# Ten transposed score blocks ahead of the spread of the routes, in a cross-attention and routed-FFN kernel

## Chip, core and metric

One Trainium2 chip, one of its cores. The metric is device microseconds (us) of one execution; a kernel's time is the median of its runs. TensorE is called PE, VectorE DVE, ScalarE ACT, GpSimd POOL, SyncE SP.

## What is computed

Eight batches of 256 tokens by 512 features. The reference, cut to its two halves:

```
def _L0_xattn_ref(q, k, v, q_norm_w, k_norm_w, w_out):       # 16 heads, 4 KV heads, head size 32
    q = _rms_norm(q, q_norm_w); k = _rms_norm(k, k_norm_w)
    q = q * cos + _rotate_half(q) * sin                       # k likewise
    scores = jnp.einsum('bgnqd,bgkd->bgnqk', qg, k) * scale
    scores = jnp.where(causal, scores, -1e+30)
    attn = jax.nn.softmax(scores, axis=-1)
    out = jnp.einsum('bgnqk,bgkd->bgnqd', attn, v)
    return out @ w_out.T
def _L0_ffn_ref(x, A, B, W, bias):                            # 64 adapters of rank 16, top 4
    vecs = jnp.einsum('arh,bsh->bsar', A, x)
    arrows = jnp.linalg.norm(vecs, axis=-1)
    _, idx = jax.lax.top_k(arrows, TOPK)
    routes = jax.nn.one_hot(idx, 64, dtype=x.dtype).sum(-2) / TOPK
    v = jnp.einsum('bsa,bsar->bsr', routes, vecs)
    delta = jnp.einsum('bsa,ajr,bsr->bsj', routes, B, v)
    return jnp.einsum('bsh,jh->bsj', x, W) + bias + delta
x = x + tanh(g_xattn) * _L0_xattn_ref(_layernorm(x), ctx, ctx, ...)
x = x + tanh(g_ffn) * _L0_ffn_ref(_layernorm(x), A, B, W, bias)
```

## The kernel before, in words

The program is a software pipeline over batches, written by hand as one program per engine; every engine runs its own program strictly in its written order and waits on semaphores. A step i works on up to three batches: A (attention of batch i), F (the FFN of batch i-1) and N (queries and keys of batch i+1). `run` (L300) makes ten steps: two that fill the pipeline, the second of them step 0 ("ANX", attention of batch 0 beside the last weight splits), then steps 1 to 5 in a loop ("FANX") and steps 6 ("FAN"), 7 ("FA") and 8 ("F"). Steps 1 to 7 hold both A and F.

A step's 256 tokens are two query tiles of 128. `scores_T(u)` (L497) makes one transposed block of scores, 128 keys by 4 heads x 128 queries, in one matmul. Blocks st0 to st3 are tile 0 (one for each KV head g); st4 to st11 are tile 1, for each g first the diagonal block of keys and then the full one (`tile_of`, L279). `exponentials(u)` (L685) on ACT takes block u from PSUM to SBUF. POOL masks the eight diagonal blocks (L1113, in the order st0 to st3, st4, st6, st8, st10), each after the exponential of its own block; it waits on the count of exponentials done (1 to 4, then 5, 7, 9, 11). `attend(0)` and `attend(1)` (L523, matmuls at L536) are the row sums and the values product of tile 0, `attend(2)` and `attend(3)` those of tile 1: attend(2) waits for all eight masks and all twelve exponentials.

The routes: DVE picks the top four (`route`, L865, ending with L882), PE transposes the choice (`mask_transposed`, L507), ACT copies it out (L730), PE spreads it with eight matmuls into four banks (`mask_spread`, L514, matmuls L519), and ACT copies the four banks to SBUF (L741, semaphore `spread_ready`). DVE then runs `choose` (L886): four multiplies of the adapter vectors by the spread routes (L892, each waits for its own copy), then three adds in a tree (L897, L899, L901), which end with `vsum_ready`. Behind it DVE has, in this order, the softmax quotients of the two tiles (`inverse_sums` L905, `quotient` L919, `quotient_lo`), the low parts of the next queries and keys, the routed products u_hi and u_lo (`spread_v`, L937), and `residual` (L958), which makes the normalised input of the FFN for tile 0 and tile 1 (L975). PE's transposes of that input (`y_transposed`, L423, matmuls L427) wait for it; they stand inside `delta` (L577), between the two halves of the work on token tile 1.

Order on PE in a step with A and F: sixteen blocks of untransposed scores for the maxima (L442) between four groups of adapter vectors, norms, st0 to st3, two products of `base` (the FFN's dense part, L485), `mask_transposed`, st4 and st5, four products of `base`, `mask_spread`, three products of `base`, st6 to st11, attend(0), attend(1), three transposes of the next queries and keys (L565), attend(2), attend(3), `chosen_sum` (L554), the output projection (`project`, L568), `delta`.

PSUM: six banks are handed out in rotation along the list `UNITS`; a unit's bank is its place in that list modulo 6 (`bank_of`, L66), and `take` (L402) makes PE wait until the reader of the bank's last unit is done. So the list must follow PE's order, and a new order gives new banks and new waits.

Of the kernel before, what the change touches and what calls it, by code (L numbers as in the profile page):

```python
# [46 lines left out]
def _unit_order():  # L47
    u = []
    for v in range(4):
        u += [("A", "scores", 4 * v + k) for k in range(4)] + [("F", "vecs", v)]  # L50
    u += [("A", "maxT", 0), ("F", "ssq", 0), ("F", "normT", 0)]
    u += [("A", "st", n) for n in range(4)]
    u += [("F", "maskT", 0)] + [("A", "st", n) for n in range(4, 6)]
    u += [("F", "spread", v) for v in range(4)] + [("A", "st", n) for n in range(6, 12)]
    u += [("A", "pv", 0), ("A", "pv", 1), ("N", "qkT", 0), ("N", "qkT", 1), ("N", "qkT", 2)]
    u += [("A", "pv", 2), ("A", "pv", 3), ("F", "vsum", 0)]

    u += [("A", "yT", 0), ("A", "yT", 1), ("A", "proj", 0), ("A", "proj", 1)]
    return u


UNITS = _unit_order()
PLACE = {(kind, n): at for at, (_, kind, n) in enumerate(UNITS)}

# [18 lines left out]
def build(nc, a):  # L83
    ctx = ExitStack()
    with ctx:
        def sb(name, shape, dt=F32):
            return ctx.enter_context(nc.sbuf_tensor(name, [P, *shape], dt))
# [72 lines left out]
        spread = sb("spread", [ROUTES, SEQ], BF16)  # L160
# [48 lines left out]
        def wait(eng, name, batch, done=None):  # L209

            eng.wait_ge(S[name], PER[name] * batch + (PER[name] if done is None else done))  # L211
# [67 lines left out]
        def tile_of(u):  # L279

            return (u, 0, 0) if u < KV else ((u - KV) // 2, 1 - (u - KV) % 2, 1)
# [118 lines left out]
        def _(pe):  # L400
            def step(i, here, before):
                def take(kind, n, implied=None):  # L402


                    held = held_before(kind, n, here, before)
                    if held:
                        stage_, k, m, ago = held
                        name, count = READ[k](m)
                        if name != implied:
                            wait(pe, name, i + AHEAD[stage_] - ago, count)  # L410
                    return bank(kind, n)
# [9 lines left out]
                f, n = i - 1, i + 1  # L421
# [75 lines left out]
                def scores_T(u):  # L497

                    if u == 0:
                        wait(pe, "shift_stacked", i)  # L500
                    ps = take("st", u)
                    g, kb, t = tile_of(u)
                    nc.tensor.matmul(ps[:, :], k_stack[0:SHIFT_ROW + 1, g, kb * P:(kb + 1) * P],  # L503
                                     q_stack[0:SHIFT_ROW + 1, g * GROUP:(g + 1) * GROUP, t * P:(t + 1) * P],
                                     start=True, stop=True).then_inc(S["st_done"], 1)
# [17 lines left out]
                def attend(u):  # L523

                    t, with_values = u // 2, u % 2
                    if u == 0:
                        wait(pe, "values_loaded", i)
                    if not with_values:
                        wait(pe, "masked", i, 4 * (t + 1))
                        wait(pe, "exp_done", i, (4, 12)[t])  # L530
                    ps = take("pv", u)
                    for kb in range(t + 1):
                        for g in range(KV):
                            pr = probs1[:, g, kb, :] if t else probs0[:, g, :]
                            l = values[:, kb, g * HD:(g + 1) * HD] if with_values else ones[:, :]
                            ins = nc.tensor.matmul(ps[g * HD:(g + 1) * HD, :], l, pr, start=(kb == 0),  # L536
                                                   stop=(kb == t), skip_group_check=True)
                    ins.then_inc(S["pv_done"], 1)
# [18 lines left out]
                def qk_transposed(u):  # L557
                    if u < TILES:
                        wait(pe, "q_roped", n, u + 1)
                    else:  # L560
                        wait(pe, "k_roped", n)
                    ps = take("qkT", u)
                    for c in range(CHUNKS if u < TILES else TILES):
                        src = roped[:, u, c * P:(c + 1) * P] if u < TILES else k_rope[:, c, :]
                        ins = nc.tensor.transpose(ps[:, c * P:(c + 1) * P], src, ident)  # L565
                    ins.then_inc(S["qkT_done"], 1)
# [32 lines left out]
                F, A, N = "F" in here, "A" in here, "N" in here  # L599
# [20 lines left out]
                    base(1, 3, 5 if A else 3)  # L620
                    mask_transposed()
                if A:
                    for u in range(4, 6):
                        scores_T(u)
                if F:
                    base(1, 5 if A else 3, 9 if A else 5)
# [3 lines left out]
                        base(1, 9, 12)  # L630
                if A and not F:

                    for u in range(6, 10):
                        scores_T(u)
                    attend(0)
                    for u in range(10, 12):
                        scores_T(u)
                    attend(1)
                    for u in range(3):
                        qk_transposed(u)  # L640
                elif N and not F:
                    for u in range(3):
                        qk_transposed(u)
                elif A:
                    for u in range(6, 12):
                        scores_T(u)
                    attend(0)
                    attend(1)
# [21 lines left out]
                elif A:  # L670
                    both_y_transposed()

            run(pe, step)


        @block.scalar
        def _(act):
# [4 lines left out]
            def step(i, here, before):  # L682
                f, n = i - 1, i + 1

                def exponentials(u):  # L685
                    g, kb, t = tile_of(u)
                    to = probs1[:, g, kb, :] if t else probs0[:, g, :]
                    wait(act, "st_done", i, u + 1)
                    nc.scalar.activation(to, bank("st", u)[:, :], ACT.Exp).then_inc(S["exp_done"], 1)  # L689
# [43 lines left out]
                    for c in (4, 5, 6):  # L733
                        wait_split(act, c)
                if "A" in here:
                    for u in range(4, 6):
                        exponentials(u)
                if "F" in here:
                    for v in range(4):
# [2 lines left out]
                                       bank("spread", v)[:, :].rearrange("p (k t) -> p k t", k=2)  # L742
                                       ).then_inc(S["spread_ready"], 1)
                if "A" in here:
                    for u in range(6, 12):
                        exponentials(u)
                if here == "ANX":
                    split_hi(8)
# [26 lines left out]
                if "A" in here:  # L775
                    quotient_hi(1)
                    for t in range(TILES):
# [3 lines left out]
                                       ).then_inc(S["yT_hi_ready"], 1)  # L781

            run(act, step)


# [414 lines left out]
```

## Time and profile before

| | |
|---|---|
| median of 3 runs | 492.94 us (492.85 to 493.71) |
| the profiled execution | 493.81 us, span 492.1 us |
| granted TensorE clock, mean | 0.989 |
| PE busy | 431.2 us (88%) |
| DVE busy | 389.6 us (79%) |
| ACT busy | 153.0 us (31%) |
| POOL busy | 119.1 us (24%) |

The span runs from the first to the last instruction of the profiled execution; its time is 1.7 us longer than that. Busy shares are means over steps that alternate between engines, so the bound is read from one step's order of events and not from these shares. In timeline rows the columns are: start (us from the span's start), us from the first start to the last end of the merged instructions, engine, line, operation, output<-inputs, shapes, count, and in brackets the engine's idle time before and what released it. Consecutive instructions of an engine overlap a little in such rows.

### The profile page before, as it was taken

To read this page: it belongs to the slowest core of one execution; us is meant where nothing else is said; L and a number is where in the kernel's file an instruction comes from. 1 tells how busy PE (TensorE), PEld (TensorE's weight loads), DVE (VectorE), ACT (ScalarE), POOL (GpSimd) and SP (SyncE) were. 2 spreads that over 40 slices of the span, in tenths; PEclk is the share of its full clock that TensorE was granted. 3 is DMA by queue.
4 is the path that set the end of the run, shared out by engine and by line. 5 is a ranking of instruction groups with operands and counts; after the bars stand their busy time and mean duration, and the time that the engine had idled before them with its cause. 6 is when DMAs were issued, how large, how long until landed. Compare 5 with 4: busy or idle time off the path is not lost. (4 is left out here: it accounts for less than half of the span.)

```text
span 492.1 us, 8506 instructions
## 1 busy us (share of the span) xinstructions
PE 431.2 (88%) x2678; PEld 333.8 (68%) x2678; DVE 389.6 (79%) x1129; ACT 153.0 (31%) x295; POOL 119.1 (24%) x128
## 2 busy tenths in 40 slices
PE   0256769999899989999899989998999989899997
PEld 0143238857796579758886679757984889567875
DVE  6979988879896989789996989698987964595062
ACT  0443421371027301460137102640137013610320
POOL 4475652050113112130305012220205020500100
PEclk9999897999999999999999999999999999999999
DMA  6775253012511152104311252105300341000001
GB/s 220 295 175 217 88 131 97 3 55 59 147 52 55 24 130 101 55 0 107 106 44 53 56 129 71 55 3 134 120 3 1 85 131 44 2 2 30 14 1 43
DMA packets 23445, 38.59 MB, mean 78 GB/s; under 512 B 4672, under 2 KB 11968, under 8 KB 23424
## 3 DMA queue, kind: packets, MB, share of 16 engines
q1 hardware_dynamic: 21888, 33.74, 24.7%
q10 hardware_dynamic: 1152, 4.19, 2.2%
q0 software_dynamic: 384, 0.39, 0.4%
q8 instruction: 11, 0.18, 0.2%
q14 instruction: 10, 0.08, 0.1%
HBM read 18.25 MB, written 4.19 MB: 46 GB/s over the span
## 5 line engine op out<-in xcount | busy, mean ns | idle before, releaser
L1113 POOL TENSOR_SCALAR_AFFINE_SELECT probs<-probs 128x512 f32<-128x512 f32 x64 | 53.2, 862 | 129.0 <-ACT probs L689 128.9
L861 DVE CUSTOM_DVE_ANT_0 probs<-bank,const 128x128 f32<-128x128 f32 (+1 forms) x256 | 74.5, 352 | 9.9 <-PE bank L442 8.4
L689 ACT ACTIVATE probs<-bank 128x512 f32<-128x512 f32 x96 | 50.9, 676 | 25.1 <-PE bank L503 25.1
L713 ACT ACTIVATE probs<-bank 128x512 f32<-128x512 f32 x32 | 19.1, 597 | 119.0 <-PE bank L416 119.0
L442 PE MATMUL bank<-k_stack,q_stack 96*128 96x256 f32 x256 | 40.7, 307 | 7.6 <-PEq L438 6.6
L442 PEld LDWEIGHTS bank<-k_stack,q_stack 96*128 96x128 f32 x256 | 37.1, 209 | 9.6 <-PEq L438 7.6
L416 PE MATMUL bank<-yT_hi,w_a_hi 128*128 128x256 f32 x256 | 42.1, 287 | 0.5 <-DVE maxima L861 0.2
L416 PE MATMUL bank<-yT_hi,w_a_lo 128*128 128x256 f32 x256 | 41.5, 285 | 0.0
L416 PE MATMUL bank<-yT_lo,w_a_hi 128*128 128x256 f32 x256 | 41.2, 283 | 0.0
L1122 POOL TENSOR_TENSOR r_rms<-r_rms,minus_half 128x1 f32<-128x1 f32 x16 | 8.8, 548 | 125.2 <-DVE r_rms L972 125.2
L779 ACT CAST yT_hi<-bank 128x512 fp32r<-128x512 f32 x16 | 9.4, 586 | 93.9 <-PE bank L427 93.9
L892 DVE TENSOR_TENSOR vecs<-vecs,spread 128x512 f32<-128x512 f32 x32 | 20.0, 686 | 23.4 <-ACT spread L741 23.4
L416 PEld LDWEIGHTS bank<-yT_hi,w_a_hi 128*128 128x128 f32 x256 | 35.7, 193 | 1.5 <-DVE maxima L861 1.5
L416 PEld LDWEIGHTS bank<-yT_hi,w_a_lo 128*128 128x128 f32 x256 | 35.6, 193 | 0.0
L416 PEld LDWEIGHTS bank<-yT_lo,w_a_hi 128*128 128x128 f32 x256 | 35.4, 192 | 0.0
L416 PE MATMUL acc<-w_b_hi,u_hi 128*128 128x512 f32 x128 | 35.1, 396 | 0.1
L416 PE MATMUL acc<-w_b_lo,u_hi 128*128 128x512 f32 x128 | 34.3, 390 | 0.0
L503 PE MATMUL bank<-q_stack,k_stack 97*128 97x512 f32 x96 | 30.5, 440 | 3.3 <-DMA q_stack<-minus_max 2.8
L416 PE MATMUL acc<-w_b_hi,u_lo 128*128 128x512 f32 x128 | 31.8, 390 | 0.0
L536 PE MATMUL bank<-probs,ones 128*32 128x512 f32 x192 | 25.8, 642 | 6.1 <-POOL probs L1113 5.9
L1104 POOL TENSOR_TENSOR x_out<-x_res,gated_bias 128x1024 f32<-128x1024 f32 x8 | 20.3, 2535 | 36.1 <-DMA out<-x_out 20.2
L416 PEld LDWEIGHTS acc<-w_b_hi,u_lo 128*128 128x128 f32 x128 | 24.0, 188 | 5.4 <-DVE u_lo L942 0.3
(129 smaller groups left out, 829.6 us busy)
## 6 DMA issues: line engine op xcount, KB each, us to landing
q_stack<-vecs SPq DMA_DIRECT2D x96, 128.0 KB, 2.3
x_next<-in_x SPq DMA_DIRECT2D x8, 512.0 KB, 3.6
x_res<-in_x SPq DMA_DIRECT2D x8, 512.0 KB, 3.4
out<-x_out SPq DMA_DIRECT2D x16, 256.0 KB, 2.0
k_stack<-roped SPq DMA_DIRECT2D x84, 32.0 KB, 1.9
probs<-in_weights ACTq DMA_DIRECT2D x3, 512.0 KB, 8.6
ctx_next<-in_ctx SPq DMA_DIRECT2D x8, 128.0 KB, 3.3
in_yT<-in_weights ACTq DMA_DIRECT2D x2, 512.0 KB, 6.9
```

The source lines that it names most:

```text
L416: ins = nc.tensor.matmul(out, l, r, start=(first and k == 0), stop=(last and k == len(terms) - 1), skip_group_check=True)
L442: ins = nc.tensor.matmul(ps[:, k * SEQ:(k + 1) * SEQ], q_stack[0:SHIFT_ROW, h, t * P:(t + 1) * P], k_stack[0:SHIFT_ROW, h // GROUP, :], st ...
L503: nc.tensor.matmul(ps[:, :], k_stack[0:SHIFT_ROW + 1, g, kb * P:(kb + 1) * P], q_stack[0:SHIFT_ROW + 1, g * GROUP:(g + 1) * GROUP, t * P:( ...
L536: ins = nc.tensor.matmul(ps[g * HD:(g + 1) * HD, :], l, pr, start=(kb == 0), stop=(kb == t), skip_group_check=True)
L689: nc.scalar.activation(to, bank("st", u)[:, :], ACT.Exp).then_inc(S["exp_done"], 1)
L713: nc.scalar.activation(squares[:, 2 * v:2 * v + 2, :], ps, ACT.Square).then_inc(S["squared"], 1)
L779: nc.scalar.copy(yT_hi[:, :, t * P:(t + 1) * P], bank("yT", t)[:, :].rearrange("p (c q) -> p c q", c=CHUNKS)).then_inc(S["yT_hi_ready"], 1)
L861: dve.tensor_tensor_reduce(slot, ps[:, k * SEQ:k * SEQ + keys], mask[:, 2 * P - keys:2 * P], 1.0, LOWEST, ALU.add, ALU.max, maxima[:, t * ...
L892: dve.tensor_tensor(part, part, spread[:, 2 * v:2 * v + 2, :], ALU.mult).then_inc(S["picked"], 1)
L1104: pool.tensor_tensor(x_out[:, :, :], x_res[:, :, :], gated_bias[:, :].unsqueeze(1).broadcast_to([P, TILES, DIM]), ALU.add).then_inc(S["bia ...
L1113: pool.affine_select(out=block_, in_=block_, compare_op=ALU.is_ge, fill=0.0, base=0, pattern=[[0, GROUP], [1, P]], channel_multiplier=-1). ...
L1122: pool.tensor_tensor(r_rms[:, t:t + 1], r_rms[:, t:t + 1], minus_half[:, 0:1], ALU.pow).then_inc(S["y_rooted"], 1)
```

## The change

In steps with A and F, PE makes blocks st4 to st9 in a row behind `mask_transposed`, instead of st4 and st5 there and st6 to st9 behind the spread; only st10 and st11 remain behind it. ACT likewise runs the exponentials of st4 to st9 ahead of the four copies of the spread routes, and those of st10 and st11 behind them. `UNITS` follows, so that st6 to st11 and the four spread units take other banks. In the step without F (step 0) PE and ACT keep their order and only the banks change.

```diff
@@ -50,8 +50,8 @@
-    u += [("F", "maskT", 0)] + [("A", "st", n) for n in range(4, 6)]
-    u += [("F", "spread", v) for v in range(4)] + [("A", "st", n) for n in range(6, 12)]
+    u += [("F", "maskT", 0)] + [("A", "st", n) for n in range(4, 10)]
+    u += [("F", "spread", v) for v in range(4)] + [("A", "st", n) for n in range(10, 12)]
@@ -620,7 +620,7 @@
                 if A:
-                    for u in range(4, 6):
+                    for u in range(4, 10):
                         scores_T(u)
@@ -630,8 +630,6 @@
                 if A and not F:
 
-                    for u in range(6, 10):
-                        scores_T(u)
                     attend(0)
@@ -642,7 +640,7 @@
                 elif A:
-                    for u in range(6, 12):
+                    for u in range(10, 12):
                         scores_T(u)
@@ -733,7 +731,7 @@
                 if "A" in here:
-                    for u in range(4, 6):
+                    for u in range(4, 10):
                         exponentials(u)
@@ -742,7 +740,7 @@
                 if "A" in here:
-                    for u in range(6, 12):
+                    for u in range(10, 12):
                         exponentials(u)
```

## Rows read from the trace of the kernel before

**Rows 1.** Windows: stretch, us; PE, PEld, DVE, ACT, POOL busy; PEclk, DMA share, GB/s.

```profile
210.53:235.11 24.58, 22.50 (x128) 15.03 (x126) 22.47 (x36) 7.94 (x16) 4.71 (x5) 1.00 0.26 59
235.16:260.34 25.18, 25.14 (x184) 22.58 (x185) 23.61 (x99) 5.50 (x11) 3.69 (x2) 1.00 0.25 70
```

**Rows 2.** Timeline of ACT around the copies of the routes, step 3.

```profile
208.53 0.41 ACT L730 COPY chosenT<-bank 128x256 bf16<-128x256 bf16 x1
208.78 1.15 ACT L689 ACTIVATE probs<-bank 128x512 f32<-128x512 f32 x2
209.75 2.13 ACT L741 CAST spread<-bank 128x512 bf16<-128x512 f32 x4
211.65 3.18 ACT L689 ACTIVATE probs<-bank 128x512 f32<-128x512 f32 x6
214.05 0.78 ACT L689 ACTIVATE probs<-bank 128x512 f32<-128x512 f32 x1
...
260.34 2.07 ACT L689 ACTIVATE probs<-bank 128x512 f32<-128x512 f32 x4 [2.81 <-PE bank L503]
```

**Rows 3.** Timeline of DVE from the choice of routes on, step 3.

```profile
207.26 0.23 DVE L882 TENSOR_SCALAR chosen<-replaced 128x128 bf16<-128x128 f32 x1
210.53 2.50 DVE L892 TENSOR_TENSOR vecs<-vecs,spread 128x512 f32<-128x512 f32 x4 [3.04 <-ACT spread L741]
213.06 1.53 DVE L897 TENSOR_TENSOR vecs<-vecs 128x1024 f32<-128x1024 f32 x1
214.63 1.00 DVE L899 TENSOR_TENSOR vecs<-vecs 128x512 f32<-128x512 f32 x1
215.67 0.73 DVE L901 TENSOR_TENSOR ssqT<-vecs 128x256 f32<-128x256 f32 x1
216.32 0.70 DVE L911 STREAM_TRANSPOSE scratch<-bank 128x512 f32<-128x512 f32 x1
```

**Rows 4.** Timeline: the end of that work on DVE, and PE behind it.

```profile
234.56 0.54 DVE L975 TENSOR_SCALAR scratch<-x_res,r_aggr,r_rms 128x512 f32<-128x512 f32 x1 [0.66 <-POOL r_rms L1122]
...
235.16 0.66 PE L427 MATMUL bank<-const,scratch 128*128 128x128 f32 x4 [1.36 <-DVE scratch L975]
```

**Rows 5.** Waits view (us in total, times, longest); timeline row of step 7.

```profile
PE bank L427 <- DVE scratch L975: 12.7, 9, 2.2
...
448.86 0.66 PE L427 MATMUL bank<-const,scratch 128*128 128x128 f32 x4 [0.86 <-DVE scratch L975]
```

**Rows 6.** Timeline of PE, step 3: blocks, spread, attend(2); its wait over the span.

```profile
207.67 0.70 PE L503 MATMUL bank<-q_stack,k_stack 97*128 97x512 f32 x2
...
209.15 1.05 PE L519 MATMUL bank<-chosenT,expand 128*128 128x256 bf16 x8
...
216.36 1.92 PE L536 MATMUL bank<-probs,ones 128*32 128x512 f32 x16 [0.77 <-POOL probs L1113]
...
PE bank L536 <- POOL probs L1113: 5.9, 7, 1.6
```

**Rows 7.** Timeline of POOL's masks, step 3; last row: the middle one of three.

```profile
207.34 2.99 POOL L1113 TENSOR_SCALAR_AFFINE_SELECT probs<-probs 128x512 f32<-128x512 f32 x5 [15.81 <-ACT probs L689]
212.51 3.62 POOL L1113 TENSOR_SCALAR_AFFINE_SELECT probs<-probs 128x512 f32<-128x512 f32 x3 [2.18 <-ACT probs L689]
213.49 1.60 POOL L1113 TENSOR_SCALAR_AFFINE_SELECT probs<-probs 128x512 f32<-128x512 f32 x1
```

**Rows 8.** Timeline: DVE with POOL idle (two rows), and beside masks (step 0).

```profile
202.61 0.69 DVE L833 TENSOR_TENSOR roped<-roped,scratch 128x512 f32<-128x512 f32 x1
203.73 0.42 DVE L842 TENSOR_TENSOR k_rope<-k_norm,k_cos 128x256 f32<-128x256 f32 x1
...
47.96 1.00 DVE L833 TENSOR_TENSOR roped<-roped,scratch 128x512 f32<-128x512 f32 x1
```

**Rows 9.** Timeline of PE in step 0: block st6, and the transposes of the next keys.

```profile
46.86 2.13 PE L503 MATMUL bank<-q_stack,k_stack 97*128 97x512 f32 x4 [0.51 <-ACT probs L689]
...
56.90 0.44 PE L565 MATMUL bank<-const,k_rope 128*128 128x128 f32 x2 [3.19 <-DVE k_rope L848]
```

## The prediction

> **What bounds the kernel now.** I read one step from the steady middle, step 3, as a loop: which event has to wait for which, once round. Its period is 260.34 - 206.61 = 53.7 us, first exponential to first exponential. Call the normalised FFN input of token tile 1, which DVE writes at L975, y(1).
>
> From y(1) to the next step's first exponential, PE is the bound: busy for 25.14 of 25.18 us [rows 1]. From the first multiply of `choose` to y(1), DVE is: busy for 22.47 of 24.58 us, and what it idles there is the two round trips to POOL (0.66 us and its twin for tile 0) and short settling gaps [rows 1, 4]. The reader should see both ends of that stretch. At its end PE sits idle for 1.36 us until y(1) is there [rows 4]; this wait comes back nine times, 12.7 us in all, and step 7, which has no next queries to make, still has 0.86 us of it [rows 5]. At its beginning DVE has chosen the routes at 207.49 and then sits idle for 3.04 us until the first copy of the spread routes is done [rows 3]. Between the two stretches stands ACT, which from the first exponential on runs back to back to that copy: chosenT at 208.53, two exponentials from 208.78, the four copies from 209.75, six exponentials from 211.65 [rows 2]. So the loop is PE, then ACT up to the first copy, then DVE. Whatever stands ahead of the first copy on ACT is on it.
>
> **What the change moves.** On ACT, the exponentials of st6 to st9 go ahead of the copies. The sixth of today's group starts at 214.05 and the first at 211.65, so one takes 2.40 / 5 = 0.48 us [rows 2]; four are 1.92 us. The first copy starts at 209.75 + 1.92 = 211.67 and the first multiply on DVE at 210.53 + 1.92 = 212.45. Nothing hides this: DVE's queue has nothing ahead of `choose` that is left to do, and the softmax quotients, which are ready to run, are queued behind it. DVE's idle time before L892 grows from 3.0 to 5.0 us. **Term one: +1.92 us a step.**
>
> Does PE feed ACT in time? Blocks start some 0.3 us apart [rows 6]. Their new banks make st6, st7 and st8 wait for the exponentials of st1, st2 and st3, and st9 for the copy of chosenT, which ends at 208.94 [rows 2]; st9 is thus done near 209.5, and its exponential is due at 208.78 + 5 x 0.48 = 211.2. Four `base` products follow, which today fill most of the time from st5's end at 208.37 to the spread at 209.15 [rows 6], and the spread can run from about 210.3, against a first copy at 211.67. No cost; cover 1.3 us.
>
> **What POOL gives back.** Today the masks of st4, st6, st8 and st10 are strung out behind the copies, and the last three run from 212.51 to 216.13, on top of DVE's adds [rows 7]. Five masks with DVE idle take 2.99 us, about 0.6 each; these three take 3.62, the middle one 1.60 [rows 7]. DVE suffers too. An in-place fp32 operation of 128x512 takes 0.69 us with POOL idle and 1.00 beside masks [rows 8]; the add L899, of the same shape, takes 1.00. The add L901 takes 0.73, where a 128x256 operation takes 0.42 [rows 3, 8]. So L899 and L901, and by the same pattern L897, pay 0.31 us each; L901's end, 216.40, lies just behind the last mask's, 216.13. The Trainium skill, "SBUF — State Buffer", section "Who interferes with whom", says that a VectorE operation with two SBUF inputs and a GpSimd operation that reads SBUF lock each other out for a whole instruction, whichever begins first. By that rule an add pays only where a mask is under way when it is issued, and the sum comes to the forecast below; if the durations were the adds' own, it would come to the first rival's. The trace agrees with the rule: the middle mask, issued during L897, ends 0.50 us behind it (215.09 against 214.59).
>
> After the change the masks of st6 and st8 follow exponentials that end near 210.4 and 211.4, and run while DVE waits for the copies. Only st10's is left. Its exponential starts at 211.67 + 1.90 (four copies, 209.75 to 211.65) = 213.57, which is 1.92 after today's exponential of st6, and `choose` has also moved by 1.92; so st10's mask stands to `choose` and L897 exactly as st6's does today. L897 keeps its 1.53 us; L899 and L901 run alone. **Term two: -0.31 x 2 = -0.62 us a step.** It is bounded by 0 and -0.93 (all three freed); I take two, since the phase that decides it is the same as in rows I have.
>
> **The rest of the step.** attend(2) waits 0.77 us for the last mask today [rows 6]. That mask will end near 215.5 instead of 216.13, so this wait shrinks, and it is worth nothing: attend(3) needs the bank that DVE's first transpose (L911, 216.32 now [rows 3]) releases, the projections need the quotients, and both come 1.30 later than today. Everything for which PE waits up to y(1) thus moves by at most the net of the two terms, so PE comes to y(1) at most that much later, and y(1) itself is that much later. PE's wait at y(1) stays at 1.4 us or grows, and it has no room to win the delay back, as behind y(1) it is full until the next first exponential. SP's queue issues the next queries' and keys' DMAs behind DVE's low parts, which move with the rest; the change moves no DMA past another. POOL's queue has the same eight masks in the same order.
>
> Step 0 keeps its order. Block st6 loses a bank wait of 0.51 us, but PE waits 3.19 us for DVE a little later [rows 9], so the gain is hidden; POOL's other phase there could be worth 0.4 us either way. Step 8 has no exponentials: nothing.
>
> **The sum.** Net per step 1.92 - 0.62 = 1.30 us. All seven steps with A and F have the wait at y(1), the shortest 0.86 us [rows 5], and the ACT order that matters, so 7 x 1.30 = 9.1 us. The profiled execution took 493.81 us (span 492.1 and 1.7 around it); it becomes 502.9. It stands 0.87 above the median of the runs, so the median becomes 492.94 + 9.1 = **502.1 us**. A measurement of this kernel can tell about 0.2%, 1 us, from no change.
>
> **Rivals.**
> - The port gives nothing back: the adds keep their times, since what I read as contention belongs to them, or st10's mask falls behind and meets all three. For it: the durations hardly vary from step to step. Against it: the same 0.31 us appears in step 0 beside masks and not elsewhere [rows 8]. 7 x 1.92 = 13.4, so 506.4 us. Chance 0.12.
> - The port gives all three adds back, if st10's mask slips in between two multiplies and is done before L897: 7 x 0.99 = 6.9, so 499.9 us. It takes a mask issued some 0.17 us earlier against the fourth multiply, which by the pace of L892 begins at 212.34 today, ahead of the mask's 212.51 [rows 3, 7]. Chance 0.08.
> - ACT runs dry in the new row, a bank wait of PE being longer than I have it: about one 0.48 us exponential more a step, 7 x 1.78 = 12.5, so 505.4 us. Against: the cover of 1.3 us. Chance 0.05.
> - Faster: PE's wait for the masks at attend(2) sets the end of a step and DVE has room. Then that wait goes, 5.9 us over seven steps [rows 6], so 487.0 us. It decides if DVE has more than 1.30 us of slack between `choose` and y(1). For it: PE is the busiest engine. Against: PE stands idle for y(1) behind that point, so an earlier attend(2) only lengthens the wait there [rows 4, 5]. Chance 0.04.
> - No change: the delay is taken up by DVE's idle time elsewhere, 492.9 us. Against: the loop has no such time between `choose` and y(1) [rows 1]. Chance 0.03.
>
> **How the numbers follow.** The forecast keeps 0.68. With the two cases on its low side and its middle, the range from 499.8 (all three adds freed) to 505.6 (ACT dry) holds 0.68 + 0.08 + 0.05 = 0.81; the 506.4 of the first rival lies outside. Faster by over 0.2%: 0.04; within: 0.03; slower: 0.93.
>
> **What would show it.** Right: DVE idles about 5.0 us before L892; ACT shows six exponentials, four copies, two exponentials without a gap; L899 at 0.69 and L901 at 0.42 us with L897 still at 1.53; POOL's masks of st6 and st8 at about 0.6 us; PE's wait at L427 no shorter than 1.3 us; a step of 55.0 us. Wrong: L899 at 1.00 (first rival), L897 at 1.2 (second), ACT idle between exponentials (third), or no PE wait left at L427, in which case PE has become the bound and DVE's delay is not what I priced.

## The result, and the profile after the change

The kernel after takes **503.5 us** (median of four runs, 503.05 to 504.6) against 493.32 us for the kernel before in four runs: a ratio of 1.0207, with an interval of 1.0184 to 1.0231. The forecast was 502.1 us, with a range of 499.8 to 505.6. The execution profiled after took 503.58 us, with a span of 501.8; the one before had a span of 492.1. The new file has two lines fewer ahead of `choose`: L890, L895, L897, L899 and L973 of after are L892, L897, L899, L901 and L975 of before.

I read the same loop again: step 3, from first exponential to first exponential. First ACT's timeline of after, to be held against [rows 2]:

```profile
209.65 2.06 ACT L687 ACTIVATE probs<-bank 128x512 f32<-128x512 f32 x4 [2.81 <-PE bank L503]
211.58 0.41 ACT L728 COPY chosenT<-bank 128x256 bf16<-128x256 bf16 x1
211.83 3.11 ACT L687 ACTIVATE probs<-bank 128x512 f32<-128x512 f32 x6
214.70 2.18 ACT L739 CAST spread<-bank 128x512 bf16<-128x512 f32 x4
216.59 1.28 ACT L687 ACTIVATE probs<-bank 128x512 f32<-128x512 f32 x2
...
264.75 2.06 ACT L687 ACTIVATE probs<-bank 128x512 f32<-128x512 f32 x4 [2.81 <-PE bank L503]
```

The step is now 264.75 - 209.65 = 55.10 us long, where it was 53.73. The first copy starts 5.05 us behind the first exponential (before 209.75 - 206.61 = 3.14), so the four exponentials cost 1.91 us here. No row from 211.58 to 216.59 has an idle time in brackets: PE keeps ACT fed. Then DVE of after, beside [rows 3]:

```profile
215.53 2.50 DVE L890 TENSOR_TENSOR vecs<-vecs,spread 128x512 f32<-128x512 f32 x4 [5.00 <-ACT spread L739]
218.06 1.53 DVE L895 TENSOR_TENSOR vecs<-vecs 128x1024 f32<-128x1024 f32 x1
219.63 0.69 DVE L897 TENSOR_TENSOR vecs<-vecs 128x512 f32<-128x512 f32 x1
220.36 0.42 DVE L899 TENSOR_TENSOR ssqT<-vecs 128x256 f32<-128x256 f32 x1
```

DVE waits 5.00 us for the first copy instead of 3.04. The large add keeps its 1.53 us; the second has gone from 1.00 to 0.69 and the third from 0.73 to 0.42. POOL of after shows why, beside [rows 7]:

```profile
213.59 0.64 POOL L1111 TENSOR_SCALAR_AFFINE_SELECT probs<-probs 128x512 f32<-128x512 f32 x1 [0.22 <-ACT probs L687]
214.57 0.63 POOL L1111 TENSOR_SCALAR_AFFINE_SELECT probs<-probs 128x512 f32<-128x512 f32 x1 [0.34 <-ACT probs L687]
217.51 1.01 POOL L1111 TENSOR_SCALAR_AFFINE_SELECT probs<-probs 128x512 f32<-128x512 f32 x1 [2.31 <-ACT probs L687]
```

The masks of st6 and st8 are over before `choose` begins at 215.53. Only st10's meets DVE; it takes 1.01 us instead of 0.64 and ends at 218.52, inside the large add. The windows of the two stretches, beside [rows 1], tell the rest of the loop:

```profile
215.53:239.49 23.96, 21.34 (x121) 13.56 (x120) 21.84 (x36) 5.99 (x12) 2.11 (x3) 1.00 0.26 60
239.55:264.75 25.20, 25.14 (x184) 22.58 (x185) 23.62 (x99) 5.49 (x11) 3.69 (x2) 1.00 0.23 70
```

From `choose` to y(1) it is 23.96 us instead of 24.58, so 0.62 is given back; from y(1) to the next first exponential it is 25.20 us with PE full, as before. Last PE of after, in its timeline:

```profile
213.30 1.10 PE L519 MATMUL bank<-chosenT,expand 128*128 128x256 bf16 x8
...
218.76 1.92 PE L536 MATMUL bank<-probs,ones 128*32 128x512 f32 x16
221.46 1.92 PE L536 MATMUL bank<-probs,values 128*32 128x512 f32 x16 [0.78 <-DVE scratch L909]
...
239.55 0.66 PE L427 MATMUL bank<-const,scratch 128*128 128x128 f32 x4 [1.58 <-DVE scratch L973]
```

and the waits view of after:

```profile
PE bank L427 <- DVE scratch L973: 14.0, 9, 2.2
...
PE bank L536 <- DVE scratch L909: 5.6, 7, 1.0
```

attend(2) at 218.76 no longer waits for a mask, but that time has not come off the step: PE has 0.78 us of wait at attend(3) and 1.58 at y(1) instead (before 1.36, [rows 4]).

**Where the 9.7 us of span came from.** The first exponential of step 1 comes at 99.42 us instead of 99.06; in the six steps from there to that of step 7 the kernel loses 8.06 us (330.07 against 322.01), 1.34 a step; from there to the end another 1.3. Together that is 9.7.

### The profile page after: what moved, and what is told of

Its sections match the earlier page's. It is cut to its first block and busy times, and to the rows that moved or that the text cites. A ratio compares the mean times of both kernels' runs of the same rounds, so it can differ in the third digit from the quotient of the medians.

```text
span 501.8 us, 8516 instructions
## 1 busy us (share of the span) xinstructions
PE 435.9 (87%) x2678; PEld 330.4 (66%) x2678; DVE 385.3 (77%) x1129; ACT 152.9 (30%) x295; POOL 109.7 (22%) x128
## 5 line engine op out<-in xcount | busy, mean ns | idle before, releaser
L1111 POOL TENSOR_SCALAR_AFFINE_SELECT probs<-probs 128x512 f32<-128x512 f32 x64 | 43.7, 706 | 131.9 <-ACT probs L687 131.8
L890 DVE TENSOR_TENSOR vecs<-vecs,spread 128x512 f32<-128x512 f32 x32 | 20.0, 685 | 37.1 <-ACT spread L739 37.1
L565 PE MATMUL bank<-const,roped 128*128 128x128 f32 x64 | 10.5, 309 | 22.4 <-DVE roped L831 22.4
L536 PE MATMUL bank<-probs,values 128*32 128x512 f32 x192 | 24.0, 598 | 5.6 <-DVE scratch L909 5.6
```

What stands on the lines that cost most here:

```text
L890: dve.tensor_tensor(part, part, spread[:, 2 * v:2 * v + 2, :], ALU.mult).then_inc(S["picked"], 1)
L1111: pool.affine_select(out=block_, in_=block_, compare_op=ALU.is_ge, fill=0.0, base=0, pattern=[[0, GROUP], [1, P]], channel_multiplier=-1). ...
```

## The experiments

Each was timed beside the kernel before on the same chip. Diffs are against the kernel before unless another is named.

**Half the dose: two blocks moved.** Like the change, but with 8 in place of 10 in the row, so that only st6 and st7 move.

```diff
-                    for u in range(4, 6):
+                    for u in range(4, 8):
                         exponentials(u)
...
-                    for u in range(6, 12):
+                    for u in range(8, 12):
                         exponentials(u)
```

> Only st6 and st7 are moved ahead of the spread, on PE and on ACT. Theory (ACT's order sets the delay, 0.48 us for each exponential ahead of the copies; POOL's masks block DVE's adds one at a time): 2 x 0.48 = +0.96 us a step; the masks of st8 and st10 take the places that those of st6 and st8 have now, so L897 stays 1.53, L899 stays 1.00 and only L901 falls to 0.42, -0.31. Net +0.65 x 7 = +4.6 us against the kernel before. Rival (the delay comes from PE's later spread, not from ACT's order): the same sign, but the first copy would start behind an idle ACT. Rival (the port gives nothing back): +6.7 us.

Measured: 499.76 us against 494.53, ratio 1.012 [1.010, 1.0139]. The timeline of this kernel, step 3, whose first exponential is at 208.31:

```profile
212.41 2.15 ACT L741 CAST spread<-bank 128x512 bf16<-128x512 f32 x4
...
215.74 1.54 DVE L897 TENSOR_TENSOR vecs<-vecs 128x1024 f32<-128x1024 f32 x1
217.32 1.00 DVE L899 TENSOR_TENSOR vecs<-vecs 128x512 f32<-128x512 f32 x1
218.36 0.43 DVE L901 TENSOR_TENSOR ssqT<-vecs 128x256 f32<-128x256 f32 x1
```

The first copy is 4.10 us behind the first exponential, 0.96 more than before: half of 1.91. One mask, st6's, is out of the way, and one add, the last, is shorter. The step is 54.44 us, 0.71 more; six steps run from 0.66 to 0.72. In all it is 5.2 us, where 4.6 were expected. The copies' row has no idle time in brackets, so the first rival, in which ACT stands idle ahead of them, is out; so is the second, with the last add shorter.

**PE's half alone: two blocks moved on PE, ACT's order as before.** The same `UNITS` and the same order on PE, but ACT keeps two exponentials ahead of the copies.

```diff
-                    for u in range(4, 6):
+                    for u in range(4, 8):
                         scores_T(u)
...
-                    for u in range(6, 12):
+                    for u in range(8, 12):
                         scores_T(u)
```

> PE makes st6 and st7 ahead of the spread, ACT keeps the order of the kernel before (copies ahead of the exponential of st6). Theory: the spread on PE comes some 0.5 us later, at about 209.7, which the first copy on ACT (209.75) just about hides: 0 to +0.4 us a step, at most +3 us in all, with ACT idle ahead of the first copy by that much; far below the +4.6 of the run with ACT's order moved too only if PE's order is not the cause. Rival (PE's order is what costs): as slow as the run that moves both, or slower.

Measured: 499.66 us against 494.53, ratio 1.0104 [1.0087, 1.0121], so about +5 us, above what was expected. The six steps fall into two kinds: four are 0.3 us longer than before (54.02 to 54.04, and 53.38 where it was 53.09), and two, the second and the fifth, take 55.54 and 55.68. In a short step the first copy starts 3.45 us behind the first exponential, 0.31 later than before, since the spread on PE starts 0.48 later. Windows of a long step (from 154.48) and a short one:

```profile
154.48:210.02 55.54, 53.47 (x334) 40.42 (x333) 47.10 (x140) 17.37 (x35) 11.25 (x12) 0.97 0.26 68
210.02:264.04 54.02, 51.83 (x334) 40.26 (x333) 46.92 (x140) 17.48 (x35) 11.24 (x12) 1.00 0.26 70
```

and, of the same kernel, the stretch in the long step and its like in the short one:

```profile
162.00:163.50 1.50, 1.50 (x8) 0.32 (x12) 1.47 (x2) 1.14 (x3) 1.50 (x2) 0.50 0.00 0
216.08:217.50 1.42, 1.42 (x8) 0.70 (x9) 1.39 (x2) 1.32 (x3) 1.18 (x2) 1.00 0.00 0
```

PE's timeline of this kernel in the long step, and a later row of DVE there:

```profile
160.54 1.46 PE L503 MATMUL bank<-q_stack,k_stack 97*128 97x512 f32 x4 [1.29 <-ACT probs L689]
161.93 1.93 PE L536 MATMUL bank<-probs,ones 128*32 128x512 f32 x8
163.63 1.87 PE L536 MATMUL bank<-probs,values 128*32 128x512 f32 x8
...
168.66 0.72 DVE L911 STREAM_TRANSPOSE scratch<-bank 128x512 f32<-128x512 f32 x1 [1.05 <-PE bank L536]
```

With PE ahead of ACT in the list of banks, st8 waits 1.29 us for a bank that an exponential has yet to empty. The wait is alike in both kinds of step, but in the two long ones the granted clock of the stretch behind it is 0.50 to 0.54, the lower level, 1.2 GHz, and attend(0) and attend(1) take 1.93 and 1.87 us, where they take 1.07 and 1.04 in the short step. DVE's second transpose then waits 1.05 us for attend(2), a wait that the short step does not have. What follows: PE's order and its banks by themselves cost 0.3 us a step, not the 0.71 of the run above, in which ACT moved as well and PE had no such wait. Of the rest, the profiled execution (501.25 us, span 7.4 us longer than before) shows 2.9 us in the two long steps; a third fall of the clock, from 434.96 on, lies in step 7, which together with step 8 takes 1.4 us longer; and step 1 begins 1.4 us later, the cause of which is open. The +0.3 does not carry over to the change itself, where ACT runs without a gap.

**The adds without masks beside them.** In steps 1 to 7, POOL writes ones to the blocks of st6, st8 and st10 instead of masking them, at the same time and to the same place.

```diff
+                        if u > 4 and "F" in here:
+                            pool.memset(block_, 1.0).then_inc(S["masked"], 1)
+                            continue
```

> The kernel before, with the last three masks (of st6, st8, st10) of steps 1 to 7 replaced by POOL writing ones over the same blocks: the masking of these blocks is left out, POOL writes but reads no SBUF, all waits stay. Theory (the adds are blocked by POOL's reads, and DVE's chain from the first multiply to y(1) sets the step): L897, L899, L901 take 1.22, 0.69, 0.42 us instead of 1.53, 1.00, 0.73; -0.93 x 7 = -6.5 us against the kernel before, and PE's wait at L427 falls from 1.36 to about 0.4 us. Rival (the durations are the adds' own, or a write blocks as a read does): adds and time unchanged.

Measured: 487.54 us against 494.53, ratio 0.9867 [0.9851, 0.9884]. Timeline of this kernel:

```profile
210.84 1.23 DVE L897 TENSOR_TENSOR vecs<-vecs 128x1024 f32<-128x1024 f32 x1
212.10 0.69 DVE L899 TENSOR_TENSOR vecs<-vecs 128x512 f32<-128x512 f32 x1
212.83 0.42 DVE L901 TENSOR_TENSOR ssqT<-vecs 128x256 f32<-128x256 f32 x1
...
210.28 0.52 POOL L1114 MEMSET probs<- 128x512 f32 x1 [2.17 <-ACT probs L689]
211.26 0.52 POOL L1114 MEMSET probs<- 128x512 f32 x1 [0.46 <-ACT probs L689]
212.24 0.53 POOL L1114 MEMSET probs<- 128x512 f32 x1 [0.45 <-ACT probs L689]
...
232.03 0.66 PE L427 MATMUL bank<-const,scratch 128*128 128x128 f32 x4 [1.29 <-DVE scratch L975]
```

The adds take 1.23, 0.69 and 0.42 us: 0.30, 0.31 and 0.31 less than in [rows 3]. The second memset lies wholly inside L897 and the third inside L899, and each takes 0.52 or 0.53 us, as the first does; the mask issued inside L897 in [rows 7] took 1.60 and ended behind the add. So DVE does not hold up POOL's write as it held up the masks, which read SBUF, and each memset is over before the next add begins (the first ends at 210.80, L897 begins at 210.84). Whether a write still under way when an add begins would delay it, this run does not show: no memset was. The Trainium skill, "SBUF — State Buffer", section "Who interferes with whom", says that a VectorE operation with two SBUF inputs contends with a GpSimd operation that reads SBUF and not with one that only writes it; these rows agree as far as they go. The step is 52.85 us, 0.88 less. One expectation missed: PE's wait at L427 did not shrink to 0.4 but stands at 1.29. PE comes earlier too, since attend(2) has nothing left to wait for.

**The masks put back beside the adds, in the kernel after.** POOL holds the mask of st6, and with it the two behind it, until the fourth copy is done. Diff against the kernel after:

```diff
+                        if u == 5 and "F" in here:
+                            settled_wait(pool, "spread_ready", f, 4)
```

> The changed kernel, but POOL's mask of st6 (and with it those behind it) also waits for the fourth copy of the routes, so that the masks of st6, st8 and st10 run on top of DVE's multiplies and adds again. Theory: two more DVE operations a step are blocked, +0.62 us a step and up to +0.93: +4.3 to +6.5 us against the changed kernel, +14 to +16.5 against the kernel before. Rival (the port gave nothing back, and the shorter adds have another cause): equal to the changed kernel, +10 us.

Measured: 508.26 us against 494.53, ratio 1.0295 [1.0275, 1.0315]. Timeline of this kernel:

```profile
217.63 3.38 POOL L1113 TENSOR_SCALAR_AFFINE_SELECT probs<-probs 128x512 f32<-128x512 f32 x3 [3.77 <-ACT spread L739]
...
216.02 2.93 DVE L890 TENSOR_TENSOR vecs<-vecs,spread 128x512 f32<-128x512 f32 x4 [5.00 <-ACT spread L739]
...
220.56 1.00 DVE L897 TENSOR_TENSOR vecs<-vecs 128x512 f32<-128x512 f32 x1
```

That is 13.7 us, just short of the 14 to 16.5 expected. The masks start earlier against the multiplies than in the kernel before, and what they hold up is now a multiply (four take 2.93 instead of 2.50), L895 (1.53) and L897 (1.00), while L899 runs alone in 0.42. The step is 55.84 us, 0.74 more than in the kernel after: 0.43 + 0.31. What POOL gave back is lost again, and the price moves to whichever operation a mask meets.

**The other way round: the spread ahead of all of tile 1.** PE and ACT do `mask_spread` and the copies before st4 and st5, and ACT takes chosenT ahead of the fourth exponential.

```diff
-                    for u in range(4):
+                    for u in range(3):
                         exponentials(u)
...
+                if "A" in here:
+                    exponentials(3)
...
-                if "A" in here:
-                    for u in range(4, 6):
-                        exponentials(u)
```

> The change turned round: on PE the spread stands ahead of all tile 1 blocks, on ACT the copy of chosenT stands ahead of the fourth exponential and the four copies of the routes ahead of the exponentials of st4 and st5. Theory (what stands ahead of the first copy on ACT sets DVE's chain): the first copy now starts 3.14 us behind the first exponential; it can start 2.37 behind it, when the spread on PE is there; -0.77 us a step, with all three adds still blocked by masks; -0.77 x 7 = -5.4 us against the kernel before, PE's wait at L427 down to some 0.6 us. Rival (PE, not DVE, sets the step): no change, with PE's wait at L427 gone.

Measured: 489.16 us against 494.27, ratio 0.9893 [0.9877, 0.9910]. ACT in the timeline of this kernel:

```profile
205.64 1.58 ACT L688 ACTIVATE probs<-bank 128x512 f32<-128x512 f32 x3 [2.81 <-PE bank L503]
...
208.16 2.05 ACT L739 CAST spread<-bank 128x512 bf16<-128x512 f32 x4 [0.17 <-PE bank L519]
```

The copy starts 2.52 us behind the first exponential, 0.62 sooner, not the 0.96 that two exponentials fewer are worth: ACT now stands idle for the spread on PE. The step is 53.18 us, 0.55 less; seven of them make 3.9 us, which is also what the profiled executions differ by (493.81 and 489.91). The median's further 1.2 us is not explained by the step. So the total, 5.1 us where 5.4 were expected, came out by luck: the step won 0.55 and not 0.77. PE still waits 0.69 us at y(1), so the rival, in which PE sets the step, is out.

**The masks on PE.** In the kernel before, st6, st8 and st10 get their mask as a second matmul that adds a bf16 mask to the block in PSUM; POOL keeps the other five.

```diff
+                    masked_here = u in (6, 8, 10)
...
+                    if masked_here:
+                        ins = nc.tensor.matmul(ps[:, :], mask_bf[:, :],
+                                               ident_bf[:, :].unsqueeze(1).broadcast_to([P, GROUP, P]),
+                                               start=False, stop=True, skip_group_check=True)
...
-                    for u in range(8):
+                    for u in range(5):
```

> The kernel before, with the masks of st6, st8 and st10 taken from POOL: PE adds the causal mask to these three blocks with a bf16 matmul behind the scores (all of the result is computed). Theory: the adds fall to 1.22, 0.69, 0.42 us as when POOL only wrote, -0.92 x 7 = -6.5 us; PE's three matmuls (0.7 us) fall where it waits for ACT. Rival (they lengthen PE's work where it is bound): -2 to -4 us.

Measured: 485.31 us against 494.27, ratio 0.9821 [0.9804, 0.9837]. Timeline of this kernel:

```profile
206.69 0.39 PE L509 MATMUL bank<-ident_bf,mask_bf 128*128 128x512 bf16 x1
...
210.76 0.42 DVE L908 TENSOR_TENSOR ssqT<-vecs 128x256 f32<-128x256 f32 x1
...
229.96 0.66 PE L428 MATMUL bank<-const,scratch 128*128 128x128 f32 x4 [0.78 <-DVE scratch L982]
```

The step is 52.81 us, as with the memsets, and so is the mechanism. But it gained 9.0 us where 6.5 were expected, because step 1 begins 2.46 us sooner (96.60 instead of 99.06). Step 0 itself, from its own first exponential to that of step 1, takes 51.81 us instead of 54.80, or 2.99 less; it began 0.53 later. The last section says where most of this comes from.

**Both of the last two.** The spread ahead of tile 1, and all four masks of tile 1 on PE.

> Both of the above, and the mask of st4 on PE too. DVE's chain would be 0.77 + 0.92 = 1.69 us a step shorter, but PE has only 1.36 + 0.77 us of waits a step and 0.9 more work: PE becomes the bound, so about -1.2 us a step, -8.5 us (-7 to -11.8), PE's wait at L427 near 0. Rival (no bound by PE): -11.8.

Measured: 485.05 us against 494.27, ratio 0.9805 [0.9789, 0.9822]; not to be told from the run before. DVE's timeline of this kernel:

```profile
213.90 0.72 DVE L916 STREAM_TRANSPOSE scratch<-bank 128x512 f32<-128x512 f32 x1 [0.77 <-PE bank L543]
```

The second transpose behind the adds, that of tile 1's row sums, waits 0.77 us for attend(2): DVE comes so early that PE is the bound there too. The step is about 53.0 us, 0.7 less than before and not the 1.2 expected, and PE still waits 0.68 us at L427, where next to nothing was expected. That the total, 9.2 us, is near the expected 8.5 is luck: step 1 begins 2.83 us sooner (96.23), much as in the run before. The two gains don't add.

**The change, with the masks on PE.** The kernel after with the same masks on PE for st6, st8 and st10, to see whether its one blocked add is all that POOL costs it. The diff against it is that of the masks on PE above.

> The changed kernel with the masks of st6, st8 and st10 on PE, as in the run that did so to the kernel before: no mask is left near DVE's adds, so the two terms come apart. Theory: L897 falls from 1.53 to 1.22 and a step from 55.10 to about 54.8 us, which against the 52.85 of the same masks with the old order is the whole +1.92 of ACT's order; step 0 gains the 2.5 us that it gained there. In all about +4.5 to +5 us against the kernel before. Rival (the delay and the masks' relief are not independent): a step outside 54.6 to 55.0.

Measured: 500.11 us against 493.39, ratio 1.0132 [1.0115, 1.0149]. DVE's timeline of this kernel, step 3:

```profile
216.29 1.23 DVE L902 TENSOR_TENSOR vecs<-vecs 128x1024 f32<-128x1024 f32 x1
217.55 0.69 DVE L904 TENSOR_TENSOR vecs<-vecs 128x512 f32<-128x512 f32 x1
218.28 0.42 DVE L906 TENSOR_TENSOR ssqT<-vecs 128x256 f32<-128x256 f32 x1
```

The large add is down to 1.23 us, the step from 55.10 to 54.81. Against the kernel before with its masks on PE the step is 54.81 - 52.81 = 2.00 us longer: the four exponentials alone, with nothing given back. The total is 6.7 us above the kernel before, more than expected, because step 1 begins only 0.79 us sooner here (98.27) and not 2.46; step 0 takes 53.25 us, where it took 51.81 with the old order.

**All of it in one sum.** Take the kernel before's step of 53.73 us, add 0.48 us for each exponential more ahead of the first copy, and what the multiplies and the three adds take more or less on DVE:

| kernel | exponentials ahead of the copies | multiplies and adds, us | sum | step 3, us |
|---|---|---|---|---|
| before | 6 | 2.50 + 3.26 | | 53.73 |
| spread first | 4 | 2.50 + 3.27 | 52.78 | 53.18 |
| two moved | 8 | 2.50 + 2.97 | 54.40 | 54.44 |
| after | 10 | 2.50 + 2.64 | 55.03 | 55.10 |
| after, masks held back | 10 | 2.93 + 2.95 | 55.77 | 55.84 |
| after, masks on PE | 10 | 2.50 + 2.34 | 54.73 | 54.81 |
| before, masks on PE | 6 | 2.50 + 2.34 | 52.81 | 52.81 |
| before, memsets | 6 | 2.50 + 2.34 | 52.81 | 52.85 |

Only the spread ahead of tile 1 is off by more than 0.08 us, since there ACT waits for PE (0.34 of the 0.40 us). The table leaves out PE's half alone, where the sum says no change, and both gains together, where it says 51.85 us against 53.02: there PE holds up ACT or DVE, which the sum does not know of.

## Why the forecast came out, step by step

- **Term one**, 1.92 us a step for four exponentials: measured 1.91 from first exponential to first copy. Shown by dose (0.96 for two) and by the two kernels with masks on PE, whose steps differ by 2.00. ACT's order by itself, with PE's as before, was not run.
- **PE feeds ACT**: right. The spread runs at 213.30, 3.65 us behind the first exponential (forecast about 3.7), and the first copy at 5.05. The third rival is out.
- **Term two**, -0.62 us: measured 23.96 - 24.58 = -0.62, in the two adds named, with L895 still at 1.53 us. That the masks cause it is shown from both sides: without them in the way all three adds drop by 0.3, and put back they cost 0.74. The first rival, in which the adds keep their times, and the second, in which all three are freed, are both out. The second was also mispriced: a mask that slips in ahead of L895 meets a multiply instead, as in the kernel after with its masks held back, where the fourth multiply lost 0.43 us. All three adds came free only with the masks on PE, in a step 1.08 us longer than before (the rival had 0.99).
- **attend(2)'s wait is worth nothing**: right. It is gone, and PE waits at attend(3) and y(1) instead. The faster rival is out: PE's waits for y(1) grew from 12.7 to 14.0 us over the span. With a step 1.37 us longer, the rival of no change is out too.
- **Step 0 at nothing**: right in size. Step 1 begins 0.36 us later, but 0.54 of delay are there already when DVE starts the next batch's statistics (40.61 instead of 40.07), ahead of the first of the blocks that took other banks (over all kernels here that instant lies between 39.58 and 40.90); step 0 itself gave back 0.18, inside the bounds of 0.4, for which the forecast gave no working. That it came out so even is partly luck: a DVE operation that POOL holds up for 2 us in step 0 (last section) was held up in both kernels, only another one (L831 of after, 2.77 us instead of 0.69).
- **The size**: 503.5 us is 1.4 above the forecast (which by its own terms adds up to 502.04 and not 502.1). The term that was short is the step, 1.30 against 1.34 on average and 1.37 in step 3: there the first multiply comes 0.83 us behind the first copy's start instead of 0.78, which I had kept fixed. Over seven steps that is some 0.3 us. Another 0.36 is the later start, and 0.4 that the median of before, 492.94, is 493.32 with one more run; the rest lies within the spread of the runs of after (503.05 to 504.6).

What the forecast did not see lies in the experiments: that the clock can fall behind a new wait of PE, and what step 0 hides.

## What to carry to other kernels

Ask of each engine that idles on the path what it does just before the hand-over: work that has slack (here exponentials whose reader, attend(2), starts at 216.36 in the kernel before and at 218.76 in the kernel after) belongs behind the copy that another engine stands waiting for, and each instruction put ahead of it costs its full time in every step. Price a moved instruction also by its neighbours on other engines, since the masks that went along with the exponentials paid a third of the cost back. When two gains are known, look where the bound goes before adding them.

## What the runs showed of the hardware

**A lower clock after a short gap.** In the run with PE's half alone, the granted clock fell to 0.50 shortly behind a wait of 1.29 us in two of the six steps told of (and in step 7), and stayed at 1.00 behind the same wait in the step shown beside. Each of the two falls cost some 1.5 us (55.54 and 55.68 against 54.03 and, for the fifth step, 0.3 above the 53.87 of before). Why in those steps is open; it was not tried. A wait of that length is not enough: the kernel after waits 1.57 or 1.58 us at y(1) in steps 1 to 5 and its clock stays at 1.00 from 82.09 us on.

A fall need not cost time either. In the kernel after with its masks held back, PE waits 2.04 us at attend(2) in each of steps 1 to 5, and the clock fell shortly behind that wait in steps 1, 2 and 4, which take 55.87, 56.13 and 55.86 us. Windows of step 1 and of step 3, which has no fall:

```profile
98.14:154.01 55.87, 53.34 (x334) 40.80 (x333) 47.01 (x140) 17.36 (x35) 11.20 (x12) 0.97 0.25 69
210.14:265.98 55.84, 51.98 (x334) 40.35 (x333) 47.02 (x140) 17.36 (x35) 11.15 (x12) 1.00 0.25 69
```

PE is busy 1.36 us longer in step 1, but the step is as long: PE's wait at y(1) is 0.40 us there and 1.58 in step 3, so the slower clock used up time in which PE would have stood idle. In the run with PE's half alone it made DVE wait for attend(2).

**One two-input operation of DVE held up for 2 us.** Step 0 has POOL's splits of weights (`split_lo`), each about 2.4 us long. Timeline of the kernel before, DVE and POOL:

```profile
53.75 2.63 DVE L845 TENSOR_TENSOR scratch<-k_norm,k_sin 128x128 f32<-128x128 f32 x2
...
53.66 2.37 POOL L243 TENSOR_TENSOR w_b_lo<-x_out,w_b_hi 128x1024 fp32r<-128x1024 f32 x1 [0.57 <-ACT w_b_hi L680]
```

and of the kernel before with masks on PE:

```profile
53.17 0.49 DVE L852 TENSOR_TENSOR scratch<-k_norm,k_sin 128x128 f32<-128x128 f32 x2
...
54.98 2.53 POOL L244 TENSOR_TENSOR w_b_lo<-x_out,w_b_hi 128x1024 fp32r<-128x1024 f32 x1 [4.99 <-ACT w_b_hi L687]
```

Where the split starts just ahead of DVE's operation, two small products that take 0.49 us alone take 2.63; where it starts behind them, they lose nothing, though a later operation there, L936, takes 1.99 us where its like takes 1.51 before. That is 2.1 of the 2.99 us by which step 0 is shorter with the masks on PE; DVE also meets fewer masks there. In the kernel after with masks on PE the split starts at 53.73, another operation (L853) takes 2.45 us instead of 0.42, and step 0 takes 53.25 us. In eight of the ten profiles this split holds up one operation of DVE by 2.0 to 2.2 us; in the other two, both with masks on PE and without the change, it does not, and their step 0 takes 51.81 and 51.91 us, against 53.25 to 55.37 in the eight. This is read from the traces; no run moved a split by itself. If the reading holds, up to 2 us are to be had by holding that split back.
